# Giving GpSimd the low-rank add and the normalisation of four weight tiles

## The diff under test

VectorE still adds and normalises weight tiles 0, 3, 5 and 7. For tiles 1, 2, 4 and 6 GpSimd does both, with the low-rank part that ScalarE has copied to SBUF and a copy of 1/scale in SBUF; for tiles 2, 4 and 6 it does so inside `finish` of the tile two before, between its second and third step. The quantised tile has three buffers. The transposes of x groups 2 and 3, the splits of turned weight tiles, the copies of finished units and TensorE's turns and low-rank products take other places in the order. Small tables are moved within SBUF to make room.

```diff
+        BY_POOL = (1, 2, 4, 6)
+        def by_dve(t):
+            return t + 1 - sum(b <= t for b in BY_POOL)
 # GpSimd
+            def normalize(t):
+                i = BY_POOL.index(t) + 1
+                n = w_raw[:, t % 3]
+                ng = n.rearrange("p (g n) -> p g n", g=GROUPS)
+                si = pool_inv[:, t * GROUPS:(t + 1) * GROUPS].unsqueeze(2).broadcast_to([P, GROUPS, GSIZE])
+                pool.wait_ge(w_in[t % 3], 16 * (t // 3 + 1))
+                pool.wait_ge(delta_copied, t + 1)
+                pool.tensor_tensor(n, n, delta[t % 3][:], ALU.add).then_inc(n_added, 1)
+                pool.wait_ge(n_added, i)
+                pool.tensor_tensor(ng, ng, si, ALU.mult).then_inc(n_made, 1)
             def finish(t):
                 ...
                 pool.tensor_tensor(q, q, n, ALU.add).then_inc(q_back, 1)
+                if t + 2 in BY_POOL:
+                    normalize(t + 2)
                 pool.wait_ge(q_back, t + 1)
                 ...
+            pool.wait_ge(pool_inv_set, 1)
+            pool.wait_ge(scale_ready, 1)
             split_resident(0)
+            normalize(1)
             split_resident(1)
             for t in range(OT - 1):
                 finish(t)
-                if t in (0, 2):
-                    split_resident(2 + t // 2)
+                if t in (1, 2):
+                    split_resident(1 + t)
 # VectorE
             for t in range(OT):
-                pick(t, 1, 2 if t == 0 else 3)
+                pick(t, 1, 2)
+                if t in (0, 3):
+                    prepare_x(t)
+                pick(t, 3, 4)
+                if t == 0:
+                    prepare_x(1)
+                if t + 1 < OT and t + 1 not in BY_POOL:
+                    add_delta(t + 1)
+                    normalize(t + 1)
                 if t in (2, 4, 6):
                     lo_of_w(t - 2)
-                if t == 0:
-                    prepare_x(0)
-                pick(t, 3 if t == 0 else 4, 4)
-                if t < OT - 1:
-                    add_delta(t + 1)
-                    normalize(t + 1)
-                if t == 0:
-                    prepare_x(1)
-                pick(t, 5, FIXED)
-                if t in (0, 2):
-                    prepare_x(2 + t // 2)
+                pick(t, 5, FIXED - 1)
+                if t in (2, 4, 6):
+                    lo_of_w(t - 1)
+                pick(t, FIXED, FIXED)
+                if t == 1:
+                    prepare_x(2)
                 pick_rest(t)
                 dve.wait_ge(rest_done, rest(more, t + 1, 0))
                 dve.nop(nofuse=True).then_inc(picked, 1)
-                if t in (2, 4, 6):
-                    lo_of_w(t - 1)
 # ScalarE
-            puts_at = {3: {6: 0, 8: 1}, 4: {1: 2, 3: 3, 5: 4, 7: 5, 9: 6}, 5: {1: 7, 7: 8, 9: 9},
-                       6: {2: 10, 4: 11, 6: 12, 9: 13}, 7: {1: 14, 3: 15, 7: 16, 9: 17}}
+            puts_at = {3: {8: 0, 9: 1}, 4: {3: 2, 6: 3, 8: 4, 9: 5}, 5: {1: 6, 3: 7, 9: 8},
+                       6: {2: 9, 4: 10, 6: 11, 8: 12, 9: 13}, 7: {1: 14, 4: 15, 7: 16, 9: 17}}
+            deltas_at = {0: 4, 1: 5, 3: 7, 5: 5}
             for t in range(OT):
                 for k in range(1, FIXED + 1):
                     masks(t, k, k)
-                    if k == 1:
+                    if k == 1 and t not in BY_POOL:
                         copy_delta(t)
                     if t == 0 and k == 4:
                         hi_of_x(0, 1)
-                    if k == 3 and t in (1, 3):
-                        hi_of_x(2 + t // 2, 3 + t // 2)
-                    if k == 3 and t in (2, 4, 6):
+                    if k == deltas_at.get(t):
+                        copy_delta(t + 1)
+                    if t == 2 and k == 4:
+                        hi_of_x(2, 3)
+                    if t == 3 and k == 8:
+                        hi_of_x(3, 4)
+                    if k == 7 and t in (2, 4, 6):
                         hi_of_w(t - 2)
                     ...
+                if t in (2, 4, 6):
+                    hi_of_w(t - 1)
                 masks_rest(t)
                 ...
-                if t in (2, 4, 6):
-                    hi_of_w(t - 1)
 # TensorE
             make_delta(1)
             make_delta(2)
+            make_delta(3)
             turn_w(0)
-            make_delta(3)
             turn_w(1)
-            make_delta(4)
-            turns_at = {3: 2, 7: 3, 10: 4, 15: 5, 19: 6, 22: 7}
-            deltas_at = {5: 5, 7: 6, 12: 7}
+            turns_at = {4: 2, 7: 3, 12: 4, 15: 5, 19: 6, 22: 7}
+            deltas_at = {0: 4, 2: 5, 7: 6, 10: 7}
```

More of the change, by code:

```diff
@@ L81, in cond_residual_kernel @@
         base = (nc.sbuf_base + 31) // 32 * 32
-        ctx.enter_context(nc.sbuf_tensor("plan", [P, 200 * KB // 4], F32))
+        ctx.enter_context(nc.sbuf_tensor("plan", [P, 204 * KB // 4], F32))
         def at(name, shape, kb, dt=F32):
@@ L91, in cond_residual_kernel @@
         w_raw = at("w_raw", [P, 3, I], 128)
-        w_q = at("w_q", [P, 2, I], 140)
+        w_q = [at(f"w_q{i}", [P, I], kb) for i, kb in enumerate((140, 144, 200))]
         w_eff = at("w_eff", [P, C, Q, 32], 148)
@@ L119, in cond_residual_kernel @@
         ident = sb("ident", [P, P])
[L120 to L127, removed]
+        ones = at("ones", [P, P], 112)
+        s_log = at("s_log", [P, OT * GROUPS], 113)
+        s_k = at("s_k", [P, OT * GROUPS], 114)
+        s_k1 = at("s_k1", [P, OT * GROUPS], 115)
+        s_p1 = at("s_p1", [P, OT * GROUPS], 116, I32)
+        s_p2 = at("s_p2", [P, OT * GROUPS], 117, I32)
+        s_e = at("s_e", [P, OT * GROUPS], 118)
         scale = sb("scale", [P, OT * GROUPS])
@@ L135, in cond_residual_kernel @@
         b_sb = tables[:, 12 * NCB:12 * NCB + OT * RANK].rearrange("p (t r) -> p t r", t=OT)
+        pool_inv = sb("pool_inv", [P, OT * GROUPS])
         cb_max = sb("cb_max", [P, 2])
@@ L177, in cond_residual_kernel @@
         picked = sem("picked")
+        n_added = sem("n_added")
+        n_made = sem("n_made")
+        pool_inv_set = sem("pool_inv_set")
         q_less = sem("q_less")
@@ L241, in whole @@
         def whole(t):
-            parts = [w.rearrange("p (a c i) -> p a c i", a=Q, c=C) for w in (w_q[:, t % 2], delta[t % 3][:])]
+            parts = [w.rearrange("p (a c i) -> p a c i", a=Q, c=C) for w in (w_q[t % 3][:], delta[t % 3][:])]
             return w_eff[:].rearrange("p c a i -> p a c i"), *parts
@@ L246, in scaled @@
             sc = scale[:, t * GROUPS:(t + 1) * GROUPS].unsqueeze(2).broadcast_to([P, GROUPS, GSIZE])
-            return w_q[:, t % 2].rearrange("p (g n) -> p g n", g=GROUPS), sc
+            return w_q[t % 3][:].rearrange("p (g n) -> p g n", g=GROUPS), sc
         def rest(more, t, k):
@@ L372, in split_resident @@
                                    ALU.subtract).then_inc(xlo_ready, 1)
+            def normalize(t):
[8 more added lines that the diff above has]
+                pool.tensor_tensor(ng, ng, si, ALU.mult).then_inc(n_made, 1)
             def finish(t):
-                if t == 0:
-                    pool.wait_ge(scale_ready, 1)
-                q, n = w_q[:, t % 2], w_raw[:, t % 3]
+                q, n = w_q[t % 3][:], w_raw[:, t % 3]
                 wg, sc = scaled(t)
@@ L498, in normalize @@
                 si = s_inv[:, t * GROUPS:(t + 1) * GROUPS].unsqueeze(2).broadcast_to([P, GROUPS, GSIZE])
-                dve.wait_ge(delta_added, t + 1)
+                dve.wait_ge(delta_added, by_dve(t))
                 dve.tensor_tensor(ng, ng, si, ALU.mult).then_inc(normalized, 1)
@@ L513, in _ @@
             normalize(0)
+            dve.reciprocal(pool_inv[:], scale[:]).then_inc(pool_inv_set, 1)
             dve.wait_ge(trips_set, 1)
@@ L527, in pick @@
             def pick(t, first, last):
-                q = w_q[:, t % 2]
+                q = w_q[t % 3][:]
                 for k in range(first, last + 1):
@@ L566, in _ @@
                 dve.nop(nofuse=True).then_inc(picked, 1)
-                if t in (2, 4, 6):
-                    lo_of_w(t - 1)
             dg, one = diagonal(OT - 1)
-            q, n = w_q[:, (OT - 1) % 2], w_raw[:, (OT - 1) % 3]
+            q, n = w_q[(OT - 1) % 3][:], w_raw[:, (OT - 1) % 3]
             wg, sc = scaled(OT - 1)
@@ L712, in copy_delta @@
             def copy_delta(t):
-                act.wait_ge(delta_added, t + 1)
+                if t in BY_POOL:
+                    act.wait_ge(delta_made, t + 1)
+                else:
+                    act.wait_ge(delta_added, by_dve(t))
                 if t >= 3:
@@ L728, in start_q @@
             def start_q(t):
-                if t >= 2:
-                    act.wait_ge(q_whole, t - 1)
-                act.copy(w_q[:, t % 2], pieces[:, 1, 0:1].broadcast_to([P, I])).then_inc(wq_set, 1)
+                if t >= 3:
+                    act.wait_ge(q_whole, t - 2)
+                act.copy(w_q[t % 3][:], pieces[:, 1, 0:1].broadcast_to([P, I])).then_inc(wq_set, 1)
             def masks(t, first, last):
@@ L738, in masks @@
```

(10 more changed lines are left out.)

## The computation

```python
lora_delta = lora_B @ lora_A * (32.0 / 64)
cb = codebook / clip(max(abs(codebook)), 1e-08)
scale = exp(scale_log)                              # one per row and group of 128 columns
normalized = (weight + lora_delta).reshape(O, I // 128, 128) / scale
thresholds = (cb[:-1] + cb[1:]) * 0.5
quantized = cb[searchsorted(thresholds, normalized, side='left')]
w = (quantized - normalized) + normalized
w_eff = (w * scale).reshape(O, I) + lora_delta
return x + x @ w_eff.T
```

## The kernel as it stood

| | before |
|---|---|
| median of 3 runs | 741.72 us (739.87 to 741.75) |
| the profiled execution | 739.0 us, span 737.2 us |
| PE busy in the span | 674.4 us (91%) |
| DVE busy | 461.3 us (63%) |
| ACT (ScalarE) busy | 265.2 us (36%) |
| POOL (GpSimd) busy | 224.5 us (30%) |
| share of TensorE in the chain that ended last | 84% |

### Profiler output for the unedited kernel

How to read it: one execution, slowest core, us unless ns; L and a number is a source line. 1 busy time by engine, 2 the same in 40 slices (tenths; PEclk the granted TensorE clock), 3 DMA queues, 4 the chain that set the end, 5 groups by cost and what they waited for, 6 DMA issues and landing times.

```text
span 737.2 us, 9624 instructions
## 1 busy us (share of the span) xinstructions
PE 674.4 (91%) x3250; PEld 560.9 (76%) x3250; DVE 461.3 (63%) x497; ACT 265.2 (36%) x336; POOL 224.5 (30%) x165
## 2 busy tenths in 40 slices
PE   3233979899999999999999999999999999999997
PEld 1011868799988888888888888888888888888886
DVE  6999999897952555555555555555555555555542
ACT  2777878653322222222222222222222222222210
POOL 2286756520011222222222222222222222222210
PEclk9999998999999999999999999999999999999999
DMA  9331012071610433344333434344344333333311
GB/s 203 87 83 31 29 58 79 30 158 44 151 58 28 115 107 98 109 114 114 114 114 114 114 114 114 114 114 114 114 114 113 114 109 112 101 109 101 95 57 57
DMA packets 50068, 72.19 MB, mean 98 GB/s; under 512 B 4672, under 2 KB 41664, under 8 KB 50048
## 3 DMA queue, kind: packets, MB, share of 16 engines
q1 hardware_dynamic: 48864, 71.84, 35.1%
q10 hardware_dynamic: 1184, 0.10, 0.1%
HBM read 38.37 MB, written 33.55 MB: 98 GB/s over the span
## 4 chain that ended last, share of the span: by engine, by line
PE 84%; DVE 7%; ACT 4%; issue 2%; DMA 1%; POOL 1%; DVEq 0%; ACTq 0%; SPq 0%
PE acc L913 16%; PE p_delta L953 10%; PE p_delta L955 10%; PE p_delta L954 10%; PE acc L953 6%; PE p_turn L953 6%; PE acc L955 6%; PE p_turn L954 6%; PE acc L954 6%; PE p_turn L955 6%; DVE w_q L535 3%; ACT mask L744 3%; DVE w_q L546 1%; PE p_delta L881 1%; DMA y_out<-in_condB_codebook_dram 1%
## 5 line engine op out<-in xcount | busy, mean ns | idle before, releaser
L409 POOL TENSOR_TENSOR op_f_s<-op_f_a,op_f_b 128x512 f32<-128x512 f32 x26 | 33.5, 1289 | 410.4 <-DVE op_f_b L633 410.4
L815 ACT CAST op_hi_a<-op_f_a 128x1024 fp32r<-128x1024 f32 x26 | 27.4, 1053 | 273.0 <-DVE op_f_a L633 273.0
L913 PE MATMUL acc<-w_hi,x_hi 128*128 128x256 f32 (+1 forms) x320 | 95.3, 314 | 2.4 <-DVE w_lo L524 2.4
L913 PE MATMUL acc<-w_hi,x_lo 128*128 128x256 f32 (+1 forms) x320 | 94.2, 311 | 0.0
L913 PE MATMUL acc<-w_lo,x_hi 128*128 128x256 f32 (+1 forms) x320 | 94.2, 311 | 0.0
L535 DVE COPY_PREDICATED w_q<-mask,acc 128x1024 f32<-128x1024 uint16 x64 | 84.8, 1325 | 5.4 <-ACT mask L744 3.3
L953 PE MATMUL p_delta<-w_hi,op_hi_a 128*128 128x512 f32 x208 | 80.9, 389 | 0.0
L954 PE MATMUL p_delta<-w_lo,op_hi_a 128*128 128x512 f32 x208 | 80.9, 389 | 0.0
L955 PE MATMUL p_delta<-w_hi,op_lo_a 128*128 128x512 f32 x208 | 80.9, 389 | 0.0
L638 DVE TENSOR_TENSOR op_lo_a<-op_f_a,op_hi_a 128x1024 fp32r<-128x1024 f32 x26 | 31.9, 1226 | 65.9 <-POOL op_f_s L415 65.9
L744 ACT ACTIVATE mask<-w_raw,pieces 128x1024 bf16<-128x1024 f32 x64 | 70.9, 1152 | 3.5 <-DVE w_q L535 2.1
(11 more groups left out here) (129 smaller groups left out, 1513.8 us busy)
## 6 DMA issues: line engine op xcount, KB each, us to landing
x_raw<-in_x_dram SPq DMA_DIRECT2D x120, 256.0 KB, 5.5
out_dram<-y_out SPq DMA_DIRECT2D x56, 512.0 KB, 2.7
w_raw<-in_L_cond_weight_dram SPq DMA_DIRECT2D x8, 512.0 KB, 3.9
out_dram<-y_out SPq DMA_DIRECT2D x32, 128.0 KB, 2.1
x_even<-in_x_dram SPq DMA_DIRECT2D x8, 256.0 KB, 6.6
y_out<-in_L_cond_lora_B_dram SPq DMA_DIRECT2D x1, 256.0 KB, 4.5
a_sb<-in_L_cond_lora_A_dram SPq DMA_DIRECT2D x1, 256.0 KB, 6.5
y_out<-in_condB_codebook_dram ACTq DMA_DIRECT2D x1, 64.0 KB, 4.8
```

The source lines that it names most:

```text
L409: pool.tensor_tensor(s3, a11, s1, ALU.subtract).then_inc(s_made, 1)
L815: act.copy(op_hi[k, i][:], op_f[k, i][:]).then_inc(op_hi_ready, 1)
L913: ins = pe.matmul(dst, xs, ws, start=first, stop=last)
```

## Timing with the edit

The edit cost 1.5% of the run time.

The kernel became slower: 751.99 us (750.22 to 752.48, 4 runs) against 741.32 us (739.87 to 741.75, 4 runs), a ratio of 1.0146 with a 95% interval of 1.013 to 1.0162.

A forecast was written before the change was run, and what follows sets the result against it. The prediction took the weight stage, up to about 170 us, as bound by VectorE feeding TensorE split tiles; most of the 9 us early start is lost, leaving 3 + 2 = 5 us, a little less for copies: 737.2 us, range 732.5 to 742.0.

The forecast's parts named there:

- the early start: Weight stage: with tile 1's split ahead of the last picks, the first unit starts near 68 to 69 us, 9 us earlier.
- VectorE's extra pick of tile 0: Pick at 38.96 us: took 4.00 us instead of some 1.3 beside GpSimd's split of x, which now falls elsewhere.
- the place where gain would be lost: Finish of tiles 0, 2 and 4: GpSimd's pair costs 4.2 us; for tile 2 it also waits for ScalarE's copy.
- tile 3 finished at about 103 us, as before: Weight stage: despite GpSimd's added passes and the split of x group 3, tile 3 is finished at about 103 us.
- tile 3 split near 107.5 us, so that TensorE gains 3 us at the second block: Tile 3 split near 107.5 us instead of 110.7, VectorE having no picks ahead of it; TensorE gains 3 us.
- 2 us more at the next block: Block after the second: TensorE gains about 2 us again, since the tiles behind cost VectorE less.
- The counter-case: GpSimd delays tile 3 by 5 us and more, holding ScalarE and VectorE: about 745 us; slower given 0.12.

## Review

### Why the prediction was wrong

The prediction said 737.2 us, within 732.5 to 742.0, and faster; the kernel took 751.99 us instead of 741.32.

**Main cause.** The loss of 10.7 us comes from a delay of GpSimd that fixed orders on other engines passed on and enlarged. GpSimd's pass over tile 3 that frees a raw weight buffer ended 4.5 us later (102.05 against 97.55 us). The load of weight tile 6 waits for it and stood ahead of the stores of the first units, so ScalarE's copy of the fifth unit, TensorE's eighth unit (unit 7, counted from 0), the turn of tile 3 and the second block of units all slipped, the last by 8.9 us. With the stores queued ahead of that load, and nothing else changed, the kernel took 746.64 us instead of 751.99, and the turn of tile 3 was at 106.83 us instead of 112.54: 5.7 of the 8.9 us. Another 1.6 us are tile 3 itself, which GpSimd finished too late for a turn at 105.25 us as before, and 1.6 us the longer stretch from the turn to the second block. The other part of the loss, some 4.3 us in the trace, lies ahead of and in the last block, where the change had put ScalarE's copy of unit 23 first. The traces differ by 13.1 us, the medians by 10.7.

With the stores first and the low-rank product of tile 6 moved behind unit 8 the kernel took 742.39 us, and with ScalarE's high part of tile 7 made ahead of its copy of unit 23, too, 738.78 us, below the 741.05 us of the kernel before measured beside it. GpSimd did all four tiles in that run. A part of this is no loss regained: the product's wait was 4.51 us in the kernel before and 5.39 us in the changed one, and the kernel before wasn't run with the product moved.

**Right in kind: the early start.** The prediction had the first unit at 68 to 69 us, 9 us earlier; it started at 70.83 us instead of 77.90, 7.1 us earlier. VectorE's extra pick of tile 0 fell from 4.00 to 1.72 us, as the reasoning said, which put the old 4.00 us down to GpSimd's split of x beside it. The start is now set by GpSimd, which works with no gap over 0.1 us from 31.98 us until it has finished tile 1 at 66.45 us (68.45 in the kernel before).

**Right: the place where gain would be lost.** It said that most of the gain would not last, because GpSimd's pair of passes (2.40 and 1.90 us in the trace, 4.2 us in the prediction) and a wait for ScalarE's copy (3.56 us) stand between GpSimd's steps for tile 2, with the split of x group 3 behind them.

**Wrong: tile 3 finished at about 103 us, as before.** GpSimd finished it at 106.96 us; in the kernel before, at 102.55. The wait for ScalarE's copy, which the prediction named without a size, took 3.56 us. GpSimd finished tile 2 only at 92.66 us, and the split of x group 3 behind it lasted until 97.23 us, so tile 3, whose picks were done at 89.9 us, was begun at 97.19 us.

**Wrong, and decisive: tile 3 split near 107.5 us, so that TensorE gains 3 us at the second block.** It was split at 115.9 us, and the second block started 8.9 us later than before. The prediction let TensorE turn tile 3 as soon as it was finished and didn't ask what unit 7, ahead of the turn, waits for. It never looked at the order of SyncE's queue. The trace of the kernel before showed the danger: ScalarE's copy of the fifth unit had waited 5.21 us for its store and ended at 102.15 us, 0.2 us before TensorE began unit 7. In the changed kernel unit 7 began 4.9 us later and, at a granted clock of 0.50, took 5.26 us instead of 2.87. A path without slack was taken as a path that costs nothing.

**Wrong: 2 us more at the next block.** The third block started 31.27 us after the second, against 31.45 us in the kernel before, so 0.2 us were gained. TensorE had waited 2.36 us for a split tile ahead of this block; it now waited 2.59 us for ScalarE's copy of a unit. That VectorE had less to do shortened nothing here.

**No term: the product ahead of the second block.** It waited 5.39 us for ScalarE, 0.9 us more than before, since ScalarE's high part of tile 3 had been moved ahead of the last mask of tile 4, a unit's copy and the start value of tile 5, and all of them waited with it for the turn. With the splits of tiles 3 and 5 put back where they had been, the wait was 3.05 us and the kernel took 745.72 us. The shorter wait and the clock of the profiled execution explain a part of these 6.3 us; the rest is open.

**Missed altogether: the last block.** The change puts ScalarE's copy of unit 23 ahead of the high part of tile 7. TensorE waited 2.63 us, where it hadn't waited before, and then ran 6.8 us at a granted clock of 0.75, 4.3 us together. Putting that order back was worth 3.6 us (742.39 to 738.78 us), and the prediction had no term for it.

**The counter-case was named, with too small a price.** It gave 745 us for a GpSimd that delays tile 3 by 5 us and holds ScalarE and VectorE. The trace shows that case, with tile 3 finished 4.4 us later and VectorE standing still for 11.68 us, and the time was 7 us above that price. What the price left out is the way through the stores (5.35 us by the run) and the last block, and in both the low clock behind a new wait: 2.4 us in unit 7, 1.7 us in the last block. The low clock from 119 to 129 us, 0.64, is no loss: in the kernel before, the 10 us from the same product on had 0.66. The range of 732.5 to 742.0 us left the case out.

**What GpSimd's share is.** With tile 4 alone given back to VectorE (and the product of tile 5 made after unit 4) the kernel took 743.02 us, 9.0 us less; with that, the stores first and the product behind unit 8, it took 736.27 us. Even with both orders mended, then, GpSimd's work on tile 4 costs 6.1 us (742.39 against 736.27 us). The gains of single edits (5.35, 9.0 and, for the splits, 6.3 us) add up to more than the loss, so they overlap. With tiles 1, 2 and 6 left to GpSimd the second block started at 105.86 us instead of 113.83: there the change paid, and weight tile 4 was the one that GpSimd had no time for.

### What to carry to other kernels

When an engine off the critical path gets more work, list what it releases, the buffers and the loads that wait for it, and then everything that stands behind those loads in the same in-order queue. Stores that free output buffers should not stand behind a load that waits for a compute engine. And look at waits in the old trace that end just as their result is wanted: they show no cost, yet the first delay of a few microseconds goes through them in full, and a waiting TensorE can pay again in clock, as in unit 7 here.

### What the runs showed of the hardware

VectorE's extra pick, whose mask and value both lie in SBUF, and a GpSimd pass keep each other out. In the changed kernel, timelines of VectorE and of GpSimd:

```profile
87.67 2.23 DVE L570 COPY_PREDICATED w_q<-mask,value 128x1024 f32<-128x1024 uint16 x1 [0.58 <-DVE w_q L559]
```

```profile
86.79 1.90 POOL L405 TENSOR_TENSOR w_q<-w_q,scale 128x1024 f32<-128x1024 f32 x1
88.77 3.35 POOL L410 TENSOR_TENSOR w_eff<-w_q,delta 128x1024 f32<-128x1024 f32 x1
```

The pick ends at 89.90 us, 1.2 us after GpSimd's first pass (88.69), and the second pass takes 3.35 us instead of 2.4, ending 2.2 us after the pick. The picks whose value lies in PSUM take 1.3 to 1.4 us under the same GpSimd passes. The Trainium skill, page "SBUF — State Buffer", section "SBUF: two separate sides", says that the port pair which the two engines share is an exclusive lock: a GpSimd operation, or a VectorE operation with two SBUF inputs against a GpSimd one that reads SBUF, holds it for the whole instruction, whichever starts first. The trace agrees, in both directions.

The clock behind equal waits is not equal. After 2.63 us of waiting ahead of the last block the granted clock was 0.75 over 6.8 us in the changed kernel, and 1.00 in the run with the stores first and the product moved, after 2.64 us. The two levels are 1.2 and 2.4 GHz, so 0.75 is a stretch that saw both. What decides between the two cases these runs don't show. 0.75 over 6.8 us is worth 1.7 us, two thirds of the wait itself.
